# Another order of calls on all four engines of a fused four-layer graph network

### What is the reference?

```python
def _L0(x, adj, W, a):            # attention, 4 heads of 32; layer 1 is alike, with the edge's weight in the score
    h = (x @ W) in heads
    e = leaky(e_i[:, None] + e_j[None, :], 0.2); e = where(adj > 0, e, NEG_INF)
    return softmax(e, -1) @ h
def _L2(x, ...):                  # convolution + messages + gates
    h = relu(bn1(conv1d(x, conv1_w, 0))); h = bn2(conv1d(h, conv2_w, 8))      # 1 and 17 taps
    x_conv = relu(h + x)
    s = x @ w_se.T + b_se;  A = exp(-|s_n - s_m|^2) * mask
    x_nmp = A @ relu(x @ w_msg.T + b_msg)
    gi = concat(x_conv, x_nmp) @ w_ih.T + b_ih;  gh = x @ w_hh.T + b_hh
    r, z = sigmoid(...), sigmoid(...);  n = tanh(gi_n + r * gh_n)
    return (1 - z) * n + z * x
def _L3(x, adj, ...):
    h = layer_norm(x);  return x + relu((adj @ h) @ W_rel + b_rel + h @ W_root)
for L in (_L0, _L1, _L2, _L3): x = layernorm(x + L(x))
```

### Which lines change?

The same calls with the same arguments, in another order on TensorE, ScalarE, GpSimd and VectorE, and other bank names for TensorE's calls. No function changes and no call moves to another engine. Of the diff, whole for GpSimd, and the parts of the other lists that the text speaks of:

```diff
@@ GpSimd
-            constants(3); constants(2); set_up(); extend1(); root(0, 0); split_weights(0); constants(1)
-            shift(0, 0, 3); root(0, 1); shift(0, 1, 3); split_weights(1); split_weights(2); root(0, 2); add_bias1(0)
-            split_weights(3); shift(1, 0, 1); shift(1, 1, 1); root(0, 3); add_bias1(1); sum_weights(); shift(1, 1, 2)
-            shift(1, 0, 2); root(1, 0); add_bias1(2); add_bias1(3); shift(1, 1, 3); shift(1, 0, 3); root(1, 1)
-            h1_zero(0); h1_zero(1); constants(0); distance_factors(0); low_sums(); root(1, 2); distance_factors(1)
-            h1_zero(2); h1_zero(3); root(1, 3); x2_bias(0); x2_bias(1); x2_bias(2); x2_bias(3); distance_factors(2)
+            constants(2); constants(0); constants(1); constants(3); set_up(); extend1(); split_weights(0); root(0, 0)
+            shift(0, 0, 3); shift(0, 1, 3); root(0, 1); add_bias1(0); add_bias1(1); split_weights(1); split_weights(2)
+            root(0, 2); split_weights(3); shift(1, 0, 1); root(0, 3); shift(1, 1, 1); shift(1, 1, 2); sum_weights()
+            h1_zero(0); shift(1, 0, 2); root(1, 0); shift(1, 1, 3); add_bias1(2); shift(1, 0, 3); root(1, 1)
+            distance_factors(0); h1_zero(1); low_sums(); root(1, 2); add_bias1(3); h1_zero(2); distance_factors(1)
+            x2_bias(0); x2_bias(1); root(1, 3); h1_zero(3); x2_bias(2); x2_bias(3); distance_factors(2)
@@ VectorE
...
-            maxima(0, 0, 3); extend_bias(); maxima(0, 1, 3); edges1(0); floors(0, 2); floors(0, 3); finish0(0)
-            round_weights(0); round_weights(1); extend1(); norm0(0); round_weights(2); edges1(1); round_weights(3)
-            finish0(1); maxima(1, 0, 0); pads(2); norm0(1); edges1(2); maxima(1, 1, 0); floors(1, 0); finish0(2)
...
+            maxima(0, 1, 3); edges1(0); pads(2); floors(0, 2); round_weights(0); maxima(0, 0, 3); finish0(0)
+            floors(0, 3); extend1(); round_weights(1); norm0(0); round_weights(2); pads(3); edges1(1); finish0(1)
+            maxima(1, 0, 0); round_weights(3); norm0(1); maxima(1, 1, 0); floors(1, 0); finish0(2); maxima(1, 0, 1)
...
-            norm1(0); round_sums(); finish1(1); low_x2T(0); bias_message(0); norm1(1); finish1(2); low_x2T(1)
-            differences(0); differences(1); bias_message(1); norm1(2); low_h1(0); low_h1(1); finish1(3); norm1(3)
-            weigh(0); low_bias(); differences(2); weigh(1); bias_message(2); low_x2T(2); scale_odd(0); scale_odd(1)
...
+            finish1(1); low_x2T(0); bias_message(0); round_sums(); norm1(1); finish1(2); low_x2T(1); differences(0)
+            differences(1); bias_message(1); norm1(2); finish1(3); low_h1(0); norm1(3); low_h1(1); low_x2T(2)
+            bias_message(2); scale_odd(0); weigh(0); low_x2T(3); weigh(1); scale_odd(1); differences(2); scale_conv(0)
...
-            blend(3, t=0); blend(3, t=1); moments2(3, t=0); norm2(2); twice_x3(2); moments2(3, t=1); norm2(3, t=0)
-            finish3(0); norm2(3, t=1); finish3(1); finish3(2); twice_x3(3, t=0); twice_x3(3, t=1); finish3(3, t=0)
+            blend(3, t=1); moments2(3, t=0); norm2(2); moments2(3, t=1); finish3(0); norm2(3, t=0); norm2(3, t=1)
+            finish3(1); twice_x3(2); finish3(2); twice_x3(3, t=0); twice_x3(3, t=1); finish3(3, t=0); finish3(3, t=1)
@@ TensorE, around the convolution of the first pair
...
-            back01(1, 3, name="D"); message(1, name="C"); fir_high('odd', 0, 5, 0, name="A"); fir_high('odd', 5, 9, 0)
-            turn_factors(1, name="C"); fir_high('even', 0, 5, 0, name="F"); turn_x2(2, name="C"); fir_low('odd', 0)
-            distances(0, name="E"); distances(1, name="B"); fir_high('even', 5, 9, 0); fir_low('even', 0)
...
+            turn_factors(0, name="G"); message(1, name="A"); back01(1, 3, name="B")
+            fir_high('odd', 0, 5, 0, name="H"); fir_high('odd', 5, 9, 0); state_new(1, name="C")
+            distances(0, name="D"); turn_x2(2, name="F"); fir_high('even', 0, 5, 0, name="G")
+            turn_factors(1, name="D"); fir_high('even', 5, 9, 0); conv1(2, name="C"); turn_x2(3, name="E")
+            distances(1, name="B"); message(2, name="A"); fir_low('odd', 0); fir_low('even', 0)
```

More of the change, by code:

```diff
@@ L554, in _ @@
[L554 to L564, removed]
@@ L585, in _ @@
[L585 to L589, removed]
@@ new lines, in _ @@
+            spread(0, 1, 1, name="E"); spread(0, 1, 2, name="G"); turn_scores(0, 2, 0, name="B")
+            turn_scores(0, 3, 0, name="D"); spread(0, 1, 3, name="F"); turn_scores(0, 0, 0, name="E")
+            turn_scores(0, 1, 0, name="H"); place_bias(name="B"); turn_scores(0, 2, 1, name="E")
+            spread(0, 0, 3, name="C"); aggregate(0, 0, name="B"); turn_scores(0, 0, 1, name="F")
+            turn_scores(0, 3, 1, name="D"); back01(0, 0, name="A"); turn_scores(0, 1, 1, name="G")
+            turn_scores(0, 1, 2, name="H"); turn_scores(0, 2, 2, name="C"); aggregate(0, 1, name="E")
@@ new lines, in _ @@
+            turn_x1(0, name="G"); turn_scores(0, 3, 2, name="C"); back01(0, 1, name="D"); project(1, 0, name="A")
+            turn_scores(0, 0, 2, name="B"); spread(1, 0, 0, name="F"); turn_scores(0, 0, 3, name="E")
+            spread(1, 1, 0, name="A"); turn_scores(0, 1, 3, name="C"); aggregate(0, 2, name="G"); turn_x1(1, name="E")
+            turn_scores(0, 3, 3, name="H"); turn_scores(0, 2, 3, name="D"); back01(0, 2, name="F")
+            project(1, 1, name="G"); turn_scores(1, 0, 0, name="C"); spread(1, 0, 1, name="E")
@@ new lines, in _ @@
+            aggregate(0, 3, name="H"); spread(1, 1, 1, name="A"); turn_scores(1, 1, 0, name="B"); turn_x1(2, name="H")
+            back01(0, 3, name="C"); turn_scores(1, 2, 0, name="D"); project(1, 2, name="H"); spread(1, 1, 2, name="E")
+            turn_scores(1, 3, 0, name="G"); spread(1, 0, 2, name="F"); turn_scores(1, 1, 1, name="B")
+            aggregate(1, 0, name="E"); turn_scores(1, 2, 1, name="G"); turn_x1(3, name="D"); back01(1, 0, name="B")
+            turn_scores(1, 0, 1, name="A"); project(1, 3, name="D"); turn_scores(1, 2, 2, name="F")
@@ new lines, in _ @@
+            turn_scores(1, 3, 1, name="D"); spread(1, 1, 3, name="G"); turn_scores(1, 3, 2, name="E")
+            spread(1, 0, 3, name="H"); aggregate(1, 1, name="D"); turn_scores(1, 0, 2, name="A")
+            turn_scores(1, 1, 2, name="E"); back01(1, 1, name="G"); turn_x2(0, name="H"); aggregate(1, 2, name="A")
+            message(0, name="B"); turn_scores(1, 2, 3, name="D"); turn_scores(1, 3, 3, name="F")
+            back01(1, 2, name="E"); turn_scores(1, 0, 3, name="H"); turn_scores(1, 1, 3, name="B"); conv1(0, name="F")
@@ new lines, in _ @@
+            fir_high('next', 0, 4, 0); fir_high('next', 4, 8, 0); fir_low('next', 0); message(3, name="A")
+            conv1(3, name="E"); gather(0, name="D"); gather(1, name="B"); turn_factors(2, name="A")
+            gate_early(2, 0, name="H"); gate_high(2, 0); turn_factors(3, name="D"); gate_early(0, 0, name="F")
+            gate_low(2, 0); gate_high(0, 0); gate_low(0, 0); gate_early(1, 0, name="E"); distances(2, name="C")
+            gate_early(0, 1, name="F"); gate_high(0, 1); gate_low(0, 1); gate_high(1, 0); gate_early(2, 1, name="A")
@@ new lines, in _ @@
+            gate_low(1, 0); gate_early(1, 1, name="G"); gate_high(1, 1); gate_low(1, 1); gate_high(2, 1)
+            gate_low(2, 1); distances(3, name="B"); fir_high('odd', 0, 5, 1, name="H"); fir_high('odd', 5, 9, 1)
+            fir_high('even', 0, 5, 1, name="C"); back2(0, name="B"); fir_low('odd', 1); gather(2, name="F")
+            back2(1, name="E"); fir_high('even', 5, 9, 1); fir_low('even', 1); fir_high('next', 0, 4, 1)
+            fir_high('next', 4, 8, 1); fir_low('next', 1); gather(3, name="D"); state_new(2, name="A")
@@ new lines, in _ @@
+            gate_early(0, 2, name="H"); gate_high(0, 2); gate_early(2, 2, name="C"); gate_high(2, 2); gate_low(0, 2)
+            gate_early(1, 2, name="A"); gate_high(1, 2); gate_low(1, 2); gate_low(2, 2); state_new(3, name="G")
+            gate_early(0, 3, name="D"); gate_high(0, 3); gate_low(0, 3); gate_early(2, 3, name="A"); gate_high(2, 3)
+            gate_low(2, 3); turn_h(0, name="E"); back2(2, name="H"); gate_early(1, 3, name="F"); gate_high(1, 3)
+            gate_low(1, 3); bias_rel(0, name="C"); turn_h(1, name="E"); relate(0, name="D"); convolve_root(0)
@@ new lines, in _ @@
+            bias_rel(1, name="F"); relate(1, name="E"); back2(3, name="D", t=0); bias_rel(2, name="G")
+            back2(3, name="A", t=1); convolve3(0); convolve_root(1); turn_h(2, name="B"); convolve3(1)
+            relate(2, name="B"); convolve_root(2); turn_h(3, name="C", t=0); turn_h(3, name="B", t=1); convolve3(2)
+            relate(3, name="E", t=0); relate(3, name="C", t=1); bias_rel(3, name="B"); convolve_root(3, t=0)
+            convolve_root(3, t=1); convolve3(3, t=0); convolve3(3, t=1)
@@ new lines, in _ @@
+            exps(0, 2, 2); leaky(0, 0, 3); sums_out(0, 1); copy_x1T(0); leaky(0, 1, 3); copy_he(1, 0); exps(0, 3, 2)
```

(48 more changed lines are left out.)

59 lines of the change are left out of this document (6 added, 53 removed).

### What does the profiler show before the change?

One profiled execution on the slowest core, in us unless ns is written; L12 is line 12 of the kernel. 1 busy time (PEld: TensorE's weight loads), 2 busy tenths in 40 slices (PEclk: granted clock), 3 DMA queues, 4 the chain that ended last, 5 costly groups with the idle time before them and its releaser, 6 DMA issues.

```text
span 128.2 us, 3116 instructions; the slowest of 8 cores (126.1 to 128.2 us)
## 1 busy us (share of the span) xinstructions
PE 115.0 (90%) x1026; PEld 100.7 (79%) x1026; DVE 100.3 (78%) x374; ACT 81.4 (64%) x193; POOL 70.0 (55%) x169
## 2 busy tenths in 40 slices
PE   6988999998599999797699879999999999999930
PEld 6967987968359696656396779999999999999920
DVE  0279999999796977999979895758279797699972
ACT  4009999998269999779877715557356103963480
POOL 7000440099998889999999955350300270027782
PEclk9999999999869999999999999999999999999997
DMA  3999970302030000300000000000000000000022
GB/s 83 170 319 309 339 257 21 82 5 84 0 82 0 5 5 5 82 0 0 0 0 5 0 0 5 0 3 3 0 5 0 0 0 0 0 5 0 0 84 82
DMA packets 3903, 6.54 MB, mean 51 GB/s; under 512 B 432, under 2 KB 2736, under 8 KB 3760
## 3 DMA queue, kind: packets, MB, share of 16 engines
q1 hardware_dynamic: 3456, 6.02, 15.8%
q10 hardware_dynamic: 432, 0.33, 1.2%
HBM read 5.83 MB, written 0.52 MB: 50 GB/s over the span
## 4 chain that ended last, share of the span: by engine, by line
PE 54%; DVE 18%; POOL 18%; issue 6%; ACT 1%; POOLq 1%; DVEq 0%
POOL area L832 6%; DVE area L1023 6%; POOL stat L854 4%; PE bank_H L544 4%; PE bank_F L328 3%; POOL sum_lo L800 2%; DVE stat L969 2%; POOL stat L853 2%; PE bank_C L444 2%; PE bank_F L444 2%; PE bank_F L436 2%; PE bank_C L436 2%; PE bank_F L435 2%; DVE area L978 2%; PE bank_C L435 2%
## 5 line engine op out<-in xcount | busy, mean ns | idle before, releaser
L608 ACT ACTIVATE area<-area,he 128x256 f32<-128x256 f32 x64 | 27.1, 502 | 0.2
L832 POOL TENSOR_SCALAR area<-area,small 128x256 f32<-128x256 f32 x32 | 16.2, 520 | 1.0 <-DVE small L1040 0.9
L854 POOL TENSOR_TENSOR stat<-stat,mhalf 128x2 f32<-128x2 f32 (+2 forms) x18 | 13.5, 750 | 1.5
L848 POOL TENSOR_SCALAR stat<-stat 128x2 f32<-128x2 f32 (+1 forms) x5 | 1.4, 284 | 19.8 <-DVE stat L972 19.7
L782 POOL TENSOR_TENSOR w_lo<-w_raw,w_hi 128x256 fp32r<-128x256 f32 x13 | 10.3, 821 | 0.0
L853 POOL TENSOR_SCALAR stat<-stat 128x2 f32<-128x2 f32 (+1 forms) x13 | 3.4, 260 | 9.5 <-DVE stat L972 8.6
L817 POOL TENSOR_TENSOR brz<-cst 128x2 f32<-128x2 f32 x1 | 0.2, 198 | 11.1 <-DMA cst<-in_consts 11.1
L544 PE MATMUL bank_H<-ones 128*128 128x128 f32 x20 | 4.6, 429 | 1.0 <-DVE ones L1207 1.0
L1123 DVE TENSOR_TENSOR area<-area,adjT 128x512 f32<-128x512 f32 x4 | 2.8, 707 | 3.1 <-ACT area L684 3.1
L310 PE MATMUL bank_G<-cst,area 128*128 128x128 f32 x24 | 5.0, 278 | 0.2 <-issue 0.2
L1023 DVE DVE_READ_ACCUMULATOR2_ANT small<- 128x1 f32 x64 | 5.2, 81 | 0.0
(11 more groups left out here) (544 smaller groups left out, 453.2 us busy)
## 6 DMA issues: line engine op xcount, KB each, us to landing
w_raw<-in_consts SPq DMA_DIRECT2D x1, 1664.0 KB, 12.0
adjT<-in_adjT SPq DMA_DIRECT2D x4, 256.0 KB, 2.6
adj<-in_adj SPq DMA_DIRECT2D x3, 256.0 KB, 6.2
cst<-in_consts SPq DMA_DIRECT2D x1, 633.0 KB, 8.1
x<-in_x SPq DMA_DIRECT2D x4, 128.0 KB, 8.0
xT<-in_xT SPq DMA_DIRECT2D x3, 128.0 KB, 6.0
out<-area SPq DMA_DIRECT2D x3, 128.0 KB, 1.7
adj<-in_adj SPq DMA_DIRECT2D x2, 128.0 KB, 5.2
```

Source lines behind the costliest of these rows:

```text
L608: last = act.activation(low[g][:, hp, t, h, :], sc[g][:, hp, t, h, :], ACT.Prelu, bias=he[g][:, t, at:at + 1], alpha=SLOPE)
L832: last = gp.tensor_scalar(low[g][:, hp, t, h, :], low[g][:, hp, t, h, :], 1.0, small[a][g][:, 2, at:at + 1], ALU.mult, ALU.add)
L854: last = gp.tensor_tensor(rstd, var, mhalf[:, 0:kinds * n].rearrange("p (k t) -> p k t", k=kinds), ALU.pow)
```

### How fast was the old version?

| | |
|---|---|
| time, median of 3 (lowest to highest) | 130.11 us (129.74 to 130.16) |
| the profiled execution | 130.3 us |
| its span, slowest core (all cores) | 128.2 us (126.1 to 128.2) |
| TensorE busy (matmul) | 115.0 us, 90% |
| VectorE busy | 100.3 us, 78% |
| ScalarE busy | 81.4 us, 64% |
| GpSimd busy | 70.0 us, 55% |
| mean granted TensorE clock, by core | 0.978 to 0.993 |
| chain that ended last | PE 54%, DVE 18%, POOL 18%, issue 6% |

### Did it help?

The kernel now needs 2.7% less time.

The changed kernel takes 126.53 us (median of 4, 126.46 to 126.79) where the kernel before took 130.13 us in the same session: ratio 0.9731, 95% interval 0.9705 to 0.9757, 3.6 us less. Runs in which the cores of one die show a lower clock and a time of about 139 us are left out of all ratios.

What follows compares the result with a forecast made beforehand. Up to the convolution no engine alone was the limit; TensorE, VectorE and GpSimd waits were. Savings of 1.0, 0.6 and 1.0 us made 2.6, less 1.0 returning: 130.1 - 1.6 = 128.5 us, range 126.6 to 130.9.

Steps and rivals of the forecast that it cites:

- Step one: TensorE's 1.91 us idle before the transposes at 33.64 and the slow matmuls after: both shifts behind the first root save 1.0 us.
- Step two: Colliding operations, such as the floors' 8-element operation and the four differences (1.99 us): 0.6 us expected back.
- Step three: root(0, 3) between GpSimd's two shifts at 46.70, and twice_x3(2) no longer ahead of the last moments: together 1.0 us.
- The deduction: Three engines nearly even and other calls running later: about 1.0 us of the 2.6 us gross sum returns as other waits.
- The slower side of the prediction: In-order queues meet anew, TensorE pauses another 2 us and runs slowly: 1.5 us net cost, 131.6 us; chance of slower 0.25.

### Why was the prediction wrong?

The direction was right, and so was the first thing that I said: up to the convolution the engines wait for each other, and the order of calls decides how much. The convolution and the gates did take the same time as before (33.5 us from the end of `low_sums` to the last convolution matmul before and 33.7 after, 7.7 us to the last gates in both). The size was wrong. I forecast 128.5 us with a range of 126.6 to 130.9, and 126.53 us was measured: a gain of 3.6 us where 1.6 was expected.

**The main cause of the measured outcome** is that GpSimd's queue had less to do between the calls that other engines wait for, ahead of the convolution, and that TensorE's long pause went with it. Before, 1.4 us of memsets (`constants(0)` and `constants(1)`) stood in GpSimd's list between such calls. Moving these two calls alone to the start, where GpSimd is idle for 11 us, took the kernel before from 130.2 to 127.8 us, 2.4 of the 3.6 us. 1.4 us of it is the length of the memsets: the cores with an undisturbed clock went from a mean span of 126.5 to 125.1 us. The other 1.0 us is the clock: TensorE's pause shrank from 1.9 to 1.1 us and no core ran a stretch at half clock behind it any more, where five of eight had. The changed kernel has a second means for the same end. It splits the first weights, 3.99 us of GpSimd's work that stood in front of the awaited shift, before the first root, in time in which GpSimd only waited. So with the two memset calls put back into the changed kernel the pause stayed short (0.9 us), no core had the half-clock stretch, and the kernel took 127.2 us, only 0.7 more. What the early weights are worth alone was not run.

The remaining 1.2 us did not come with GpSimd's and VectorE's late order on top of the moved memsets, which gave 128.3 and 128.1 us. With the old TensorE list, GpSimd's new order made TensorE pause for 1.9 us in one place (0.8 us with VectorE's changes as well), and wait 1.15 us instead of 0.51 for the factors of the next graph. So the new lists need each other; which of the other moves brings how much stays open.

**Step one: TensorE's pause and slow stretch, 1.0 us, by putting both shifts straight behind the first root. This is the step that failed most, by its size and by its means.** The place was right. The first shift of graph 3 moved ahead of the weights by itself (both together were not run) made the kernel 0.4 us slower, 130.66 against 130.2 us: TensorE paused a little later instead, for 1.38 us, waiting for the norm of graph 1, whose root still stood behind the weights in the same queue, and half clock followed. What ended the pause was less work in the queue: 2.4 us by the memsets alone, which the prediction's sum names nowhere, though the diff shows them leave these places.

**Step two: collisions of VectorE and GpSimd, 0.6 us.** VectorE's loss to them did fall, from 5.1 to 3.2 us. How much of the gain that is stays open, within bounds. It is not the main cause, as 2.4 us came with the memsets while the loss was still 4.8 to 4.9 us. When GpSimd's late order was added to the early memsets, the loss fell to between 3.6 and 4.0 us, and the time rose from 127.8 to 128.3 us. When shorter operations with one input took some 2.6 us of loss out of either order, the cores with an undisturbed clock gained 2.3 us in the old order and 2.2 us in the new; but the difference in loss between the two orders was then as large as before, so this does not say what keeping them apart was worth. Two pads and a root moved without regard to collisions raised the loss to 5.9 us and made the kernel 0.6 us slower, 128.4 against 127.8 us, partly by the length of a pad that now stood ahead of other work. The Trainium skill (page "SBUF — State Buffer", section "Who interferes with whom") says that a VectorE instruction with two SBUF inputs contends with a GpSimd instruction that reads SBUF and not with one that only writes it, and that the later one blocks until the first is finished. The traces agree as far as they go: an 8-column operation with two inputs took 0.65 us beside two-input operations of 0.7 us and ended within 0.05 us of one of them, and it took 0.41 us or less beside one-input operations of 0.3 and 0.4 us. Whether such a VectorE operation leaves a GpSimd operation that only writes alone was not tested here. One memset, at least, took 0.81 us instead of 0.53, while VectorE ran a pad, which has one input.

**Step three: root(0, 3) between the shifts and a norm call off the tail, 1.0 us together.** Neither brought it. From the last matmul of the gates to the end it takes 14.5 us before and 14.6 to 14.8 after, so the tail gave nothing. root(0, 3) ran about 1 us earlier when it was moved with two pads (128.4 us), and when GpSimd took the whole late order (128.3 us), and neither was faster than the 127.8 us without.

**The deduction: 1.0 us for waits that come back elsewhere.** In the changed kernel hardly any did: the stretch behind `low_sums` grew by some 0.3 us, and the longest pause of TensorE is 0.9 us. The slower side of the prediction, a new pause of 2 us with half clock behind it, did not occur there. It did occur when GpSimd's late order met TensorE's old list: 1.9 us, with half clock on one core of eight, so the fear was sound and the four lists together avoid it. That the sum had the right sign is in part luck: its largest piece, the memsets, was missing, its first term had the wrong means, the two moves of its third brought nothing, and the deduction was too large.

### What carries over to other kernels?

Look first in the queue of the engine that others wait for, and there for work that needs nothing (memsets, constants) or could run in an earlier idle stretch: it costs its own length, and where another engine's pause ends behind it, the clock as well. What a move is worth depends on the slack around it: the same two calls were worth 2.4 us in one order and 0.7 us in the other, so price a call by the wait that ends right behind it, not by its length. Engines that run in-order lists have to be moved together; one list's gain turns up as another's wait, as the pause of 1.9 us did. And if a run takes something out of both kernels in equal measure, it says what that thing costs and not whether it makes the difference between them.

### What did the runs show of the hardware?

A pause of TensorE of 1.9 us was followed by 3.4 us at the lower clock level on five of eight cores of the profiled execution. In the other runs of the same kernel it was one to seven of eight, by their mean clocks (0.977 to 0.982 against 0.987 or more), and two of eight in the profiled execution with `constants(0)` early, which has the same pause. A pause of 1.9 us later in the kernel, at 58 us, was followed by it on one core of eight; one of 1.38 us with 0.68 us more shortly after it on six; and pauses of 1.5 us and of 1.1 us alone on none. Cores of one chip with the same program and the same pause part there: it shows as 1 us between spans, and the slowest core sets the time.

The length of a collision goes with the partner's instruction. An 8-column operation of VectorE took 0.17 us alone, up to 0.65 or 0.75 beside GpSimd operations of 256 columns with two inputs, and 0.23 to 0.41 beside such with one input. It goes both ways: four GpSimd operations of a shift took 2.97 us instead of 1.87 beside VectorE's rounding of weights and an edge operation.
